# Attention bodies ordered by query half, with the output stage five bodies behind the values

**Trace summary.** One profiled execution on the slowest core, in us unless ns is written; L12 is line 12 of the kernel. 1 busy time (PEld: TensorE's weight loads), 2 busy tenths in 40 slices (PEclk: granted clock), 3 DMA queues, 4 the chain that ended last, 5 costly groups with the idle time before them and its releaser, 6 DMA issues. The chain is left out here.

```text
span 1583.0 us, 32059 instructions
## 1 busy us (share of the span) xinstructions
PE 1341.3 (85%) x12332; PEld 886.9 (56%) x12332; DVE 1007.3 (64%) x1825; ACT 981.6 (62%) x1127; POOL 592.8 (37%) x625
## 2 busy tenths in 40 slices
PE   5545999999999999999732599999999999999950
PEld 2222333344444443433321488888888888888840
DVE  3555555666666665322449578777777778787738
ACT  1224888777777777999202466667666666667632
POOL 0002555677777776121324322323232222323124
PEclk9677999999999999999755799999999999999985
DMA  4000000000000000000116375766666575657536
GB/s 146 11 10 7 8 8 8 15 28 25 28 28 28 28 22 22 22 25 28 53 49 232 115 251 200 243 221 234 230 217 241 206 255 195 250 212 234 171 112 226
DMA packets 108676, 183.79 MB, mean 116 GB/s; under 512 B 7716, under 2 KB 82468, under 8 KB 108584
## 3 DMA queue, kind: packets, MB, share of 16 engines
q1 hardware_dynamic: 101096, 162.06, 29.4%
q0 software_dynamic: 7488, 20.46, 4.1%
HBM read 159.66 MB, written 22.83 MB: 115 GB/s over the span
## 5 line engine op out<-in xcount | busy, mean ns | idle before, releaser
L327 ACT ACTIVATE EX<-psS 128x1024 f32<-128x1024 f32 x512 | 501.8, 1025 | 121.3 <-PE psS L644 110.6
L1275 PE MATMUL psG<-xh,wh 128*128 128x256 f16 x1248 | 341.0, 273 | 3.7 <-issue 2.3
L1275 PE MATMUL psG<-xh,wl 128*128 128x256 f16 x1248 | 341.0, 273 | 0.0
L1275 PE MATMUL psG<-xl,wh 128*128 128x256 f16 x1248 | 340.9, 273 | 0.0
L672 PE MATMUL psO<-EX,V 128*17 128x256 f32 x4096 | 272.6, 384 | 0.0
L1156 DVE SCALAR_TENSOR_TENSOR wl<-wf,wh 128x2048 f16<-128x2048 f32 x117 | 266.8, 2281 | 0.0
L948 ACT ACTIVATE wh<-wf 128x2048 f16<-128x2048 f32 x117 | 223.6, 1912 | 0.0
L644 PE MATMUL psS<-QT,KT 64*128 64x512 f16 x1024 | 194.2, 388 | 15.9 <-issue 10.0
L969 ACT ACTIVATE sg<-psG 128x512 f32<-128x512 f32 x156 | 93.2, 597 | 175.4 <-PE psG L1275 175.4
L1259 PE MATMUL psY<-wh,hh 128*128 128x256 f16 x624 | 170.2, 273 | 3.0 <-issue 3.0
L1259 PE MATMUL psY<-wl,hh 128*128 128x256 f16 x624 | 170.1, 273 | 0.0
(11 more groups left out here) (191 smaller groups left out, 1878.1 us busy)
## 6 DMA issues: line engine op xcount, KB each, us to landing
wf<-w SPq DMA_DIRECT2D x117, 1024.0 KB, 8.2
wf<-ys_dram SPq DMA_DIRECT2D x16, 512.0 KB, 5.9
xA<-x SPq DMA_DIRECT2D x32, 128.0 KB, 2.1
xC<-x SPq DMA_DIRECT2D x32, 128.0 KB, 2.2
x_dram<-x SPq DMA_DIRECT2D x32, 128.0 KB, 1.7
h_dram<-h SPq DMA_DIRECT2D x32, 128.0 KB, 1.7
X<-x_dram SPq DMA_DIRECT2D x1, 4096.0 KB, 14.8
y<-X SPq DMA_DIRECT2D x8, 512.0 KB, 3.4
```

Of the source, the lines that this page charges most:

```text
L327: nc.scalar.activation(EX[:, n % EXN, :], psS[n % 2][:].rearrange("p h q -> p (h q)"), ACT.Exp, scale=SCALE).then_inc(b_exp, 1)
L1275: mm = nc.tensor.matmul(psG[p % 2][:, g, n, :], (wh, wl)[a][:, u, n, k * F + f * P:k * F + (f + 1) * P], (xh, xl)[b][:, u, k, :], start=(k ...
```

**Timings so far.**

| stretch of the span, us | PE busy | DVE busy | ACT busy | POOL busy | granted clock |
|---|---|---|---|---|---|
| 200 to 400 | 190.91 | 123.54 | 159.10 | 129.25 | 1.00 |
| 400 to 600 | 196.89 | 129.06 | 154.73 | 145.27 | 1.00 |
| 780 to 800 | 13.03 | 8.01 | 0.00 | 8.64 | 0.50 |
| 840 to 1583 | 642.88 | 559.71 | 446.75 | 212.40 | 0.93 |

**Task.**

```python
x = L0_attn_tokens                          # (4, 1024, 256), 16 heads of 16
h = layernorm(x) * (1 + ca) + sa            # ca, sa, ga, ... : six rows per batch from silu(c) @ wmod
q, k, v = split(h @ qkv_w.T + qkv_b)        # q, k: rotary turn, then normed to length 1
attn = softmax(q @ k.T * HD ** -0.5)        # per batch and head, 1024 x 1024
x = x + ga * ((attn @ v) @ out_w.T + out_b)
h = layernorm(x) * (1 + cb) + sb
x = x + gb * experts(h)                     # 8 experts, top 2 for each token; gate logits h @ gate_w
```

**Modification.** The index of a body within its batch is read the other way: the four head groups of the first query half come first, then those of the second. The output stage (`add`, `norm`) is five bodies behind instead of eight, so it starts at body 5, and the last bodies are numbered to 37 instead of 40. The waits on transposed queries and keys, on finished outputs, and the choice of the accumulator bank follow the new order.

```diff
+BACK = QUADS + 1
...
-                self.add = tile(b - TPB)
-                self.norm = tile(b - TPB - 1)
-
-        ALL = [Body(b) for b in range(-TPB - 2, BODIES + TPB + 1)]
+                self.add = tile(b - BACK)
+                self.norm = tile(b - BACK - 1)
+
+        ALL = [Body(b) for b in range(-TPB - 2, BODIES + BACK + 1)]
...
-                    bat, quad = o // (2 * QUADS), o // 2 % QUADS
+                    bat, quad, side = o // (2 * QUADS), o % QUADS, o // QUADS % 2
...
-                        AT[:, bat % 2, o % 2 * QUAD:(o % 2 + 1) * QUAD, quad * QUAD * HD:(quad + 1) * QUAD * HD].rearrange(
+                        AT[:, bat % 2, side * QUAD:(side + 1) * QUAD, quad * QUAD * HD:(quad + 1) * QUAD * HD].rearrange(
...
-                bat, quad, c, kt, p = b // (2 * QUADS), b // 2 % QUADS, b % 2, j // 2, j % 2
+                bat, quad, c, kt, p = b // (2 * QUADS), b % QUADS, b // QUADS % 2, j // 2, j % 2
...
-                elif b % (2 * QUADS) in (1, 4) and j == 0:
-                    pe.wait_ge(t_copy, 4 * (TPB * bat + TPB - 1) + (2 if b % (2 * QUADS) == 1 else 4))
+                elif b % (2 * QUADS) in (QUADS // 2, QUADS) and j == 0:
+                    pe.wait_ge(t_copy, 4 * (TPB * bat + TPB - 1) + (3 if b % (2 * QUADS) == QUADS // 2 else 4))
...
-                            mm = nc.tensor.matmul(psO[c][32 * h:32 * h + HV, q:q + PIECE], V[:, t % VRING, quad * QUAD + h, :],
+                            mm = nc.tensor.matmul(psO[b % 2][32 * h:32 * h + HV, q:q + PIECE], V[:, t % VRING, quad * QUAD + h, :],
...
-                    pe.wait_ge(o_at, 2 * QUADS * (c // TPB) + 2 * QUADS - 2 + c % TPB // QUAD + 1)
+                    pe.wait_ge(o_at, 2 * QUADS * (c // TPB) + (c % TPB // QUAD + 1) * QUADS)
```

More of the change, by code:

```diff
@@ L651, in values @@
                 b, kt = g // GROUPS, g % GROUPS
-                bat, quad, c = b // (2 * QUADS), b // 2 % QUADS, b % 2
+                bat, quad = b // (2 * QUADS), b % QUADS
                 t = TPB * bat + kt
@@ L665, in values @@
                         for h in range(QUAD):
-                            mm = nc.tensor.matmul(psO[c][32 * h:32 * h + HV, :], V16[:, bat % 2, i, quad * QUAD + h, v, :],
+                            mm = nc.tensor.matmul(psO[b % 2][32 * h:32 * h + HV, :], V16[:, bat % 2, i, quad * QUAD + h, v, :],
                                                   part[:, (first + h // 2) % 2, h % 2 * HALF:(h % 2 + 1) * HALF],
```

**Predicted.** TensorE was taken to bound attention while bodies run, and waits between engines the output tail after them. Removing 19.8 us there and adding 2.7 us in bodies took 1588.7 to about 1571.6 us; predicted 1572, range 1565 to 1579.

**Outcome.** Faster: a run takes 1.1% less time than it did.

The changed kernel takes 1569.12 us (1565.83 to 1570.2), the kernel before in runs beside it 1586.37 us: 17.25 us less, a ratio of 0.9887 with a 95% interval of 0.9859 to 0.9914. The profiled execution took 1569.55 us with a span of 1567.3 us, 15.7 us under the span before.

A forecast was written before the change was run, and what follows sets the result against it.

The forecast's parts named there:

- The main cause: Stretch behind the last attention body: three output tiles leave it, at 6.6 us each, removing 19.8 us.
- The price in the bodies: Bodies 5, 6 and 7: each grows by 0.9 us from taking in an output tile, 2.7 us in all.
- The looser wait: A batch's second body: its wait for turned queries becomes looser; no gain was counted for it.
- What sets the pace in the tail: Output stage after the last body: waits between TensorE, VectorE and GpSimd set the pace, 6.6 us a tile.
- The sum: Whole kernel: 19.8 us removed from the tail, 2.7 us added in bodies, net 17.1 us, giving about 1571.6 us.
- The feared way to slower: Experts stage: clock 0.89 instead of 0.93 makes 743 us about 776, the kernel about 1605; slower had chance 0.03.

**Why the prediction was right, and where a step of it missed.**

**The main cause.** Three output tiles left the stretch behind the last attention body, in which nothing else is left to do, and went into three bodies that had none. In the trace the stretch from the last output copy to the last norm shrank from 52.3 to 33.1 us, 19.2 us; the forecast was three intervals of 6.6 us, 19.8 us. The three that left were of 6.7 us each, but the tail's second interval grew from 5.4 (768.9 to 774.3) to 6.3 us (770.2 to 776.5). The shorter tail counted nearly in full, as forecast: from the last norm to the first gate-and-up matmul of the experts are 74.3 us before and 74.9 us after. With the new order alone, and the output stage still eight bodies behind, the kernel took 1584.83 us beside 1584.6 us before: the order by itself is worth nothing. With the output stage seven, six and five bodies behind, the ratio to the kernel before was 0.998, 0.9943 and 0.9893: each tile that leaves the tail pays.

**The price in the bodies: right.** The forecast took the spacing of bodies with an output tile minus that of bodies without, 20.36 - 19.45 = 0.9 us, so 2.7 us for three. Of the output copies that mark the bodies, the first comes 0.2 us earlier and the twenty-second 2.6 us later (592.5 against 589.9 us): 2.8 us. The reason that a tile costs so little there is in the same stretch of the two traces: TensorE got 1.9 us more work per body and lost 1.0 us of idle time per body, mostly a wait for VectorE's copies of transposed keys (2.6 us before, 0.6 us after, in two bodies).

**The looser wait: right.** No gain was forecast for the later wait on transposed queries and keys, and the order alone showed none.

**What sets the pace in the tail: the step that missed.** The prediction said that waits between engines set the pace there. That was half of it. With spare matmuls in TensorE's gaps the granted clock of the tail stayed at 1.00 instead of 0.50, a tile took 5.1 instead of 6.7 us, and the kernel 1563.69 us, 20.9 us less than the kernel before, where the changed kernel takes 17.25 us less. TensorE's own steps are links of the chain: the projection takes 2.04 us at half the clock and 1.10 us at the full one. Each removed interval of 6.7 us contains about 1.6 us of slow clock. The sum was not hurt, since the intervals were measured at that clock and removed with it. GpSimd, which the prediction counted among the chain, was no link of it: in a step of the tail after the change its norm ended at 783.97 us, and the transposes that read it began at 786.04 us, after VectorE's sum of another tile.

**The rest of the span was not neutral piece by piece.** The forecast left everything else as it was. In the traces two short dips of the clock changed places: the kernel before has one near its 24th body, where a body took 21.4 us and after the change 19.8 us; the changed kernel has one near the end of the experts' matmuls, which lengthens the end by 1.6 us. They cancel (-1.6 and +1.6 us). That they did is luck as far as the forecast goes. The feared way to slower, an experts stage at a granted clock of 0.89 instead of 0.93, did not come: the stage ran at 0.92, and from its first to its last gate-and-up matmul took 627.9 us in both traces (888.9 to 1516.8 and 871.6 to 1499.5 us).

**The size.** 1572 us was forecast (1571.6 by the sum), 1569.12 us measured. The measured difference of 17.25 us is that of the sum, 17.1 us. So close an agreement is in part luck: the two profiled executions differ by 15.7 us, and the interval of the ratio spans 13.6 to 22.4 us. Most of the 2.9 us between the forecast and the measured time lies in the kernel before, which took 1586.37 us in the runs beside the changed one and 1588.72 us in those that the forecast started from.

**What to carry to other kernels.**

Where a stage trails a loop by a fixed number of steps, count the steps left when the loop is over, and price each by the spacing of its marks in the tail minus the growth of a loop step that takes it in: here 6.7 us against 0.9 us. Ask which data really set that delay; reordering the loop so that a consumer's inputs are complete sooner may cost nothing itself and free the shorter delay. The thin chain of this tail also paid for a slower TensorE clock, 1.6 of 6.7 us for a tile, so price the links on TensorE at the granted clock of the stretch.

**What the runs showed of the hardware that was not expected.**

The tail ran at half the clock although no single wait of TensorE there was long. In the changed kernel TensorE was busy 16.62 of 26.5 us there, and its longest wait in that stretch was 0.9 us; the clock was 0.50 (1.2 GHz). With spare matmuls it was busy 19.35 of 20.3 us at 1.00 (2.4 GHz). The Trainium skill, in "TensorE: Matmul & The Clock Gate", section "Part 1: The HAM clock gate", says that "the default state is throttled, and activity releases the throttle"; the trace agrees, 0.50 against 1.00 for the same chain.

The dip near the 24th body went with the delay in all seven profiles: it was present in the one profile each of the kernels with the output stage eight (both orders), seven and six bodies behind, and absent in all three profiles with five behind (the changed kernel twice, and the one with the busy tail). Seven profiles make chance unlikely but do not rule it out. TensorE waits there 2.3 us for one copy of transposed keys in the kernel before and in the changed one alike, at 0.93 in the one and 1.00 in the other over the stretch from 612 to 636 us. Why the same wait costs the clock in one and not in the other was not settled.
